# Pair loads split into single tiles, in three rings of one-tile units, in an eight-core graph layer

## The chip, the cores and the metric

The kernel runs on all eight cores of one Trainium2 chip, one launch, each core with an eighth of the users. The metric is the device time of the slowest core in microseconds. Before the change the median of three runs is 185.16 us (184.34 to 185.2).

## The reference

For 10000 users and 10000 items of 128 features, in float32:

```
h   = item_feat @ W_item.T + b_item            # 10000 x 128
n   = relu(layernorm(x))                       # 10000 x 128
out = x + relu(adj @ h + n @ W_user.T + b_user)
```

`adj` is 10000 x 10000, 400 MB, and dense in memory. Each core reads its own 1250 rows of it, 50 MB, and all of `item_feat`, 5 MB.

## The kernel before, in words

A core holds its share of `adj` transposed: 78 tiles of 128 items by 1250 users, and a tail of 16 items. The output is accumulated transposed, 128 features by 1250 users, in three PSUM banks of 416, 418 and 416 columns (`sums`, lines 28 and 181). To keep float32 precision with the faster matmul type, each operand is split in a high part (a rounded copy) and a low part (what the rounding left). A tile then costs nine products: high by high, high by the low part of `h`, low by high, in each of three banks (lines 452 to 475).

The work of a tile goes through four engines, tied by semaphores:

- SP loads the tile from HBM into `a_ring` (line 256). It waits until VectorE has made the low part of the piece that last used the slot.
- ScalarE waits for the load and copies the tile, rounded, into `high_ring` (line 287).
- VectorE subtracts that copy from the tile and writes `low_ring` (line 361). That also frees the slot of `a_ring`.
- TensorE makes the nine products (`multiply_high`, `multiply_low`), and their end frees the slots of `high_ring` and `low_ring`.

What moves through this chain is a piece (lines 38 to 50). The first two tiles are pieces of one tile, then come 29 pieces of two tiles (tiles 2 to 59), then 12 of one tile (60 to 71). The last six tiles are cut by banks instead: for each bank pieces of three tiles, in the last bank of 3, 2 and 1, so that one bank after the other is finished. The three rings have slots of fixed size, big enough for a pair: six for loads, four for high parts, three for low parts (line 52).

The weights of these products, `h`, are made in the same loop. Items come in groups of six tiles. SP loads group g ahead of the piece that holds tile 6g-10 (`LOAD_BEFORE`), TensorE multiplies it ahead of the same piece (`H_BEFORE`), VectorE adds the bias after the piece that holds tile 6g-8 (`BIAS_AFTER`), and ScalarE and VectorE split it after the piece that holds tile 6g-5 (`H_AFTER`, lines 72 to 75). The order on each engine is the program's order: each engine runs one loop over the pieces, and the work of the items, of the layer norm and of the tail hangs at fixed piece numbers (lines 82 to 92). SP issues all loads from one queue in the order of its loop.

Of the kernel before, what the change touches and what calls it, by code (L numbers as in the profile page):

```python
# [19 lines left out]
P = 128  # L20
# [8 lines left out]
BANKS = len(WIDTHS)  # L29
BANK_AT = [sum(WIDTHS[:b]) for b in range(BANKS)]  # L30
END_TILES = 6
PAIRS = (TILES - END_TILES) // 2
SINGLES = (0, *range(PAIRS - 6, PAIRS))

END_CUTS = ((3, 3), (3, 3), (3, 2, 1))
SLOT = -(-max(2 * USERS, END_TILES * max(WIDTHS)) // 16) * 16

Piece = namedtuple("Piece", "tiles banks")
PIECES = []
for pair_ in range(PAIRS):  # L40
    for tiles_ in ((2 * pair_,), (2 * pair_ + 1,)) if pair_ in SINGLES else ((2 * pair_, 2 * pair_ + 1),):
        PIECES.append(Piece(tiles_, tuple(range(BANKS))))
LAST_PIECE = []
for bank_, cuts_ in enumerate(END_CUTS):
    t_ = TILES - END_TILES
# [3 lines left out]
    LAST_PIECE.append(len(PIECES) - 1)  # L49
N_PIECES = len(PIECES)  # L50

A_SLOTS, HIGH_SLOTS, LOW_SLOTS = 6, 4, 3


GROUP_SIZES = (END_TILES,) * (TILES // END_TILES)
# [2 lines left out]
GROUP_PIECE = [next(i for i, piece in enumerate(PIECES) if t in piece.tiles) for t in GROUP_TILE]  # L58
GROUP_OF = [g for g, size in enumerate(GROUP_SIZES) for _ in range(size)]
GROUP_COLS = END_TILES * HID  # L60
LOAD_LEAD, H_LEAD, BIAS_LEAD, SPLIT_LEAD = 10, 10, 8, 5
ITEM_SLOTS, SUM_SLOTS, H_SLOTS = 4, 2, 3


# [14 lines left out]
ROUND = 4  # L79
ROUNDS = -(-XG // ROUND)  # L80

TAIL_LOAD = 5
TAIL_WEIGHTS = 6
TAIL_HIGH = (8, 9)
TAIL_LOW = (9, 11)
TAIL_PRODUCT = 13
STATS_FIRST = 6
DEVIATION = 0
NORMAL = (3, 4, 5)
NORMAL_ROUNDS = (5, 6, 7)  # L90
USER_PRODUCT = 10
WARM = 7


# [8 lines left out]

assert USERS * CORES == N_USER and sum(WIDTHS) == USERS and TAIL <= 32 and BIAS + 2 <= P
assert sum(GROUP_SIZES) == TILES and GROUP_TILE[-1] == TILES - END_TILES
assert len(END_CUTS[-1]) < min(HIGH_SLOTS, LOW_SLOTS + 1)
assert all(sum(cuts) == END_TILES for cuts in END_CUTS)


# [9 lines left out]
def pitch(cols):  # L119
    return -(-cols // 64) * 64  # L120


PIECE_AT = [sum(P * pitch(piece_cols(piece)) for piece in PIECES[:i]) for i in range(N_PIECES + 1)]


def product_cols(piece, tile, b):
# [16 lines left out]
def build(nc, adj_pieces, adj_tail, x_rows, item_groups, first_cols, later_cols, out):  # L143
    ctx = ExitStack()
    with ctx:
# [4 lines left out]
            return ctx.enter_context(nc.semaphore(name))  # L150


        a_ring = sb("a_ring", [P, A_SLOTS * SLOT])
        high_ring = sb("high_ring", [P, HIGH_SLOTS * SLOT], F32R)
        low_ring = sb("low_ring", [P, LOW_SLOTS * SLOT], F32R)

        item_ring = sb("item_ring", [P, ITEM_SLOTS * GROUP_COLS])
        h_sum = sb("h_sum", [P, SUM_SLOTS * GROUP_COLS])
# [29 lines left out]
        later_in = sem("later_in")  # L188
        x_in = sem("x_in")
        item_in = [sem(f"item_in{s}") for s in range(ITEM_SLOTS)]  # L190
        a_in = [sem(f"a_in{s}") for s in range(A_SLOTS)]
        out_stored = sem("out_stored")

        h_multiplied = sem("h_multiplied")
# [30 lines left out]

        block = ctx.enter_context(nc.Block())

        def ring(tensor, slots, i):

            at = i % slots * SLOT  # L230
            return tensor[:, at:at + piece_cols(PIECES[i])]

        def group(tensor, slots, g):
# [14 lines left out]
        @block.sync  # L248
        def _(sp):
            def load_items(g):  # L250
                if g > ITEM_SLOTS:
                    sp.wait_ge(h_multiplied, g - ITEM_SLOTS + 1)
                sp.dma_start(group(item_ring, ITEM_SLOTS, g),  # L253
                             item_groups[g * P:(g + 1) * P, :]).then_inc(item_in[g % ITEM_SLOTS], 16)

            def load_piece(i):
                if i >= A_SLOTS:
                    sp.wait_ge(low_done, i - A_SLOTS + 1)
                cols = piece_cols(PIECES[i])
                source = adj_pieces[PIECE_AT[i]:PIECE_AT[i + 1]].rearrange("(p c) -> p c", p=P)[:, 0:cols]  # L260
                sp.dma_start(ring(a_ring, A_SLOTS, i), source).then_inc(a_in[i % A_SLOTS], 16)  # L261

            sp.dma_start(first[:, :], first_cols).then_inc(first_in, 16)  # L263
            sp.dma_start(xr[:, :], x_rows).then_inc(x_in, 16)  # L264
            sp.dma_start(later[:, :], later_cols).then_inc(later_in, 16)  # L265
            for i in range(N_PIECES):
                for g in range(1, GROUPS):
                    if LOAD_BEFORE[g] == i:
                        load_items(g)
                load_piece(i)  # L270
                if i == TAIL_LOAD:
                    sp.dma_start(tail_raw[:, :], adj_tail).then_inc(tail_in, 16)
            for b in range(BANKS):
                sp.wait_ge(bank_finished, b + 1)
                cols = slice(BANK_AT[b], BANK_AT[b] + WIDTHS[b])
                sp.dma_start(out[:, cols], xo[:, cols]).then_inc(out_stored, 16)
            sp.wait_ge(out_stored, BANKS * 16)

        @block.scalar
        def _(act):  # L280
            def high_h(g):

                act.wait_ge(h_summed, g + 1)
                nc.scalar.activation(group(h_high, H_SLOTS, g), group(h_sum, SUM_SLOTS, g),  # L284
                                     ACT.Copy).then_inc(h_high_done, 1)

            def high_piece(i):
                act.wait_ge(a_in[i % A_SLOTS], (i // A_SLOTS + 1) * 16)
                if i >= HIGH_SLOTS:
                    act.wait_ge(piece_used, i - HIGH_SLOTS + 1)  # L290
                nc.scalar.activation(ring(high_ring, HIGH_SLOTS, i), ring(a_ring, A_SLOTS, i),  # L291
                                     ACT.Copy).then_inc(high_done, 1)


            act.wait_ge(eps_set, 1)
            nc.scalar.activation(std[:, 0:1], eps[:, :], ACT.Sqrt)
            for r in range(ROUNDS):
                cols = round_cols(r)
                act.wait_ge(x_t_done, r + 1)
                nc.scalar.activation(xo[:, cols], sums[r][:, 0:cols.stop - cols.start],  # L300
                                     ACT.Copy).then_inc(x_t_copied, 1)
            high_h(0)
            for i in range(N_PIECES):
                high_piece(i)
# [13 lines left out]
                if i == TAIL_LOW[1]:  # L318

                    act.wait_ge(tail_low_done, 1)  # L320
                    nc.scalar.activation(tail_moving[STACK[3]:STACK[3] + TAIL, :],
                                         tail_moving[STACK[1]:STACK[1] + TAIL, :].bitcast(F32),
                                         ACT.Copy).then_inc(tail_stacked, 1)
                if i == TAIL_WEIGHTS:
                    act.wait_ge(tail_summed, 1)
                    nc.scalar.activation(tail_weights[:, :], tail_sum[:, :], ACT.Copy).then_inc(tail_weights_high, 1)
                for r in range(ROUNDS):
                    cols = round_cols(r)
                    if NORMAL_ROUNDS[r] == i:
# [12 lines left out]

        @block.vector
        def _(dve):
# [15 lines left out]

            def low_piece(i):
                dve.wait_ge(high_done, i + 1)
                if i >= LOW_SLOTS:
                    dve.wait_ge(piece_used, i - LOW_SLOTS + 1)  # L364
                nc.vector.tensor_tensor(ring(low_ring, LOW_SLOTS, i), ring(a_ring, A_SLOTS, i),  # L365
                                        ring(high_ring, HIGH_SLOTS, i).bitcast(F32),
                                        ALU.subtract).then_inc(low_done, 1)

            def finish_bank(b):
# [59 lines left out]
        def _(pe):  # L429
# [22 lines left out]
            def multiply_high(i):  # L452

                piece = PIECES[i]
                g = GROUP_OF[piece.tiles[0]]
                a_high = ring(high_ring, HIGH_SLOTS, i)
                pe.wait_ge(h_high_done, g + 1)
                pe.wait_ge(high_done, i + 1)
                for tile in piece.tiles:
# [7 lines left out]
            def multiply_low(i):  # L467

                piece = PIECES[i]
                a_low = ring(low_ring, LOW_SLOTS, i)  # L470
                pe.wait_ge(low_done, i + 1)
                for tile in piece.tiles:
                    for b in piece.banks:
# [104 lines left out]
```

## Time and profile before

| | |
|---|---|
| median of three runs | 185.16 us (184.34 to 185.2) |
| profiled execution | 185.88 us |
| its slowest core, core 6, first to last instruction | 183.9 us |
| the other cores | 179.7 to 183.1 us |
| moved by DMA on that core | 56.94 MB, 310 GB/s over its span |
| share of 16 DMA engines that the load queue took | 93.1% |

The span is that of the core that ended last; the time of the execution holds 2.0 us more around it. All rows of the trace are from this one execution, and from core 6 unless another is named.

### The profile page before, as it was taken

The numbers are of one execution on the slowest core, as the hardware profiler recorded it, in microseconds if no ns is written. First come the engines' busy times: TensorE is split into PE (matmuls) and PEld (weight loads), VectorE is DVE, ScalarE is ACT, GpSimd is POOL, SyncE is SP. The second block draws the span as 40 slices with busy tenths as digits, with TensorE's granted clock in tenths as the row PEclk, the third lists the DMA queues.
The fourth block names the chain that finished last, engine by engine and source line by source line (L and its number), as shares of the span: only waits on it lengthen the run. The fifth ranks groups of instructions, "written<-read, shape, count | busy, mean of one in ns | idle before, by whom it ended". The sixth has DMA issues, their size and how long they took to land.

```text
span 183.9 us, 2261 instructions; the slowest of 8 cores (179.7 to 183.9 us)
## 1 busy us (share of the span) xinstructions
PE 167.2 (91%) x896; PEld 156.8 (85%) x896; DVE 138.4 (75%) x107; ACT 113.2 (62%) x86; POOL 0.2 (0%) x4
## 2 busy tenths in 40 slices
PE   6638969899999999999999996999989999999993
PEld 4527858798998999988978986999978999999992
DVE  2268079868889789569769677697878899977892
ACT  3063269978796675475566638664466975755750
POOL 0000000000000000000000000000000000000000
PEclk9997999999999999999999999999999999999998
DMA  4899999999999999999999999999999969999922
GB/s 148 206 327 314 335 341 328 343 344 324 347 314 324 367 336 324 339 335 328 346 332 326 334 341 344 343 336 334 332 331 327 314 195 302 313 310 337 391 79 93
DMA packets 9833, 56.94 MB, mean 310 GB/s; under 512 B 1104, under 2 KB 1616, under 8 KB 6112
## 3 DMA queue, kind: packets, MB, share of 16 engines
q1 hardware_dynamic: 9824, 56.81, 93.1%
q8 instruction: 7, 0.11, 0.2%
q14 instruction: 2, 0.02, 0.0%
HBM read 56.16 MB, written 0.64 MB: 309 GB/s over the span
## 4 chain that ended last, share of the span: by engine, by line
DMA 56%; PE 23%; DVE 8%; ACT 6%; SPq 3%; issue 2%; DVEq 0%
DMA a_ring<-adj_pieces 56%; PE sums L449 21%; DVE low_ring L365 8%; ACT high_ring L291 6%; SPq L261 1%; PE h_ps L442 1%; SPq L253 1%; DVE h_sum L350 1%; DVE xo L374 0%; SPq L265 0%; SPq L264 0%; SPq L263 0%; DVEq L364 0%
## 5 line engine op out<-in xcount | busy, mean ns | idle before, releaser
L365 DVE TENSOR_TENSOR low_ring<-a_ring,high_ring 128x2500 fp32r<-128x2500 f32 (+5 forms) x50 | 108.8, 2187 | 33.5 <-ACT high_ring L291 33.0
L291 ACT ACTIVATE high_ring<-a_ring 128x2500 fp32r<-128x2500 f32 (+5 forms) x50 | 91.4, 1834 | 50.8 <-DMA a_ring<-adj_pieces 50.5
L449 PE MATMUL sums<-high_ring,h_high 128*128 128x416 f32 (+1 forms) x234 | 55.1, 363 | 7.2 <-ACT high_ring L291 7.2
L449 PE MATMUL sums<-low_ring,h_high 128*128 128x416 f32 (+1 forms) x234 | 54.4, 362 | 2.1 <-DVE low_ring L365 1.9
L449 PE MATMUL sums<-high_ring,h_low 128*128 128x416 f32 (+1 forms) x234 | 52.9, 354 | 0.0
L449 PEld LDWEIGHTS sums<-high_ring,h_high 128*128 128x128 f32 x234 | 43.1, 191 | 10.0 <-issue 9.4
L449 PEld LDWEIGHTS sums<-low_ring,h_high 128*128 128x128 f32 x234 | 43.3, 191 | 7.2 <-DVE low_ring L365 6.7
L449 PEld LDWEIGHTS sums<-high_ring,h_low 128*128 128x128 f32 x234 | 44.5, 191 | 0.5
L442 PE MATMUL h_ps<-first,item_ring 128*128 128x128 f32 x144 | 17.8, 275 | 0.0
L442 PEld LDWEIGHTS h_ps<-first,item_ring 128*128 128x128 f32 x144 | 17.8, 191 | 0.0
L357 DVE TENSOR_TENSOR h_low<-h_sum,h_high 128x768 fp32r<-128x768 f32 x13 | 12.4, 951 | 0.9 <-ACT h_high L284 0.9
L284 ACT ACTIVATE h_high<-h_sum 128x768 fp32r<-128x768 f32 x13 | 10.9, 839 | 3.0 <-DVE h_sum L350 2.9
L350 DVE TENSOR_TENSOR h_sum<-h_ps,first 128x768 f32<-128x768 f32 x13 | 12.3, 950 | 0.0
L300 ACT ACTIVATE xo<-sums 128x512 f32<-128x512 f32 (+1 forms) x3 | 1.4, 528 | 8.6 <-PE sums L479 8.6
L386 DVE BATCH_NORM_STATS2 stats<-xr 128x6 f32<-128x128 f32 x10 | 2.1, 280 | 6.1 <-DMA xr<-x_rows 6.1
L442 PEld LDWEIGHTS h_ps<-first 128*128 128x128 f32 x12 | 2.6, 330 | 2.0 <-DMA first<-first_cols 2.0
L442 PE MATMUL h_ps<-first 128*128 128x128 f32 x12 | 2.9, 434 | 1.4 <-DMA first<-first_cols 1.4
L339 ACT ACTIVATE xr<-xr,shift,rstd 128x128 f32<-128x128 f32 x10 | 4.1, 480 | 0.0
L485 PE MATMUL aux<-tail_moving 128*128 128x416 f32 x7 | 2.8, 572 | 1.4 <-DVE tail_moving L380 1.4
L485 PEld LDWEIGHTS aux<-tail_moving 128*128 128x128 f32 x7 | 2.1, 324 | 1.5 <-DVE tail_moving L380 1.4
L479 PE MATMUL sums<-later,xr 128*128 128x128 f32 x10 | 1.3, 275 | 1.7 <-DMA later<-later_cols 1.7
L479 PEld LDWEIGHTS sums<-later,xr 128*128 128x128 f32 x10 | 1.1, 140 | 1.9 <-issue 1.9
(29 smaller groups left out, 22.2 us busy)
## 6 DMA issues: line engine op xcount, KB each, us to landing
a_ring<-adj_pieces SPq DMA_DIRECT2D x29, 1250.0 KB, 20.6
a_ring<-adj_pieces SPq DMA_DIRECT2D x14, 625.0 KB, 8.2
item_ring<-item_groups SPq DMA_DIRECT2D x12, 384.0 KB, 21.2
a_ring<-adj_pieces SPq DMA_DIRECT2D x3, 624.0 KB, 9.0
a_ring<-adj_pieces SPq DMA_DIRECT2D x2, 627.0 KB, 8.8
xr<-x_rows SPq DMA_DIRECT2D x1, 640.0 KB, 7.1
first<-first_cols SPq DMA_DIRECT2D x1, 512.0 KB, 4.8
a_ring<-adj_pieces SPq DMA_DIRECT2D x1, 416.0 KB, 8.2
```

What stands on the lines that cost most here:

```text
L253: sp.dma_start(group(item_ring, ITEM_SLOTS, g), item_groups[g * P:(g + 1) * P, :]).then_inc(item_in[g % ITEM_SLOTS], 16)
L284: nc.scalar.activation(group(h_high, H_SLOTS, g), group(h_sum, SUM_SLOTS, g), ACT.Copy).then_inc(h_high_done, 1)
L291: nc.scalar.activation(ring(high_ring, HIGH_SLOTS, i), ring(a_ring, A_SLOTS, i), ACT.Copy).then_inc(high_done, 1)
L339: last = nc.scalar.activation(rows, rows, ACT.Relu, bias=shift[:, g:g + 1], scale=rstd[:, g:g + 1])
L350: nc.vector.tensor_tensor(group(h_sum, SUM_SLOTS, g).rearrange("p (t h) -> p t h", t=n), h_ps[g % 2][:, 0:n * HID].rearrange("p (t h) -> p ...
L357: nc.vector.tensor_tensor(group(h_low, H_SLOTS, g), group(h_sum, SUM_SLOTS, g), group(h_high, H_SLOTS, g).bitcast(F32), ALU.subtract).then ...
L365: nc.vector.tensor_tensor(ring(low_ring, LOW_SLOTS, i), ring(a_ring, A_SLOTS, i), ring(high_ring, HIGH_SLOTS, i).bitcast(F32), ALU.subtrac ...
L386: last = nc.vector.bn_stats(stats[:, g, :], xr[:, g * HID:(g + 1) * HID])
L442: last = nc.tensor.matmul(h_ps[g % 2][:, cols], items[:, cols], w_item, start=True, stop=True)
L449: return nc.tensor.matmul(sums[b][:, 0:WIDTHS[b]], weights[:, at:at + HID], moving[:, lo:hi], start=start, stop=stop)
L479: last = nc.tensor.transpose(to[:, k * P:(k + 1) * P], xr[:, g * HID:(g + 1) * HID], ident)
L485: nc.tensor.matmul(aux[:, 0:WIDTHS[0]], tail_moving[:, 0:P], tail_moving[:, 0:WIDTHS[0]], start=True, stop=True)
```

## The change

All pieces ahead of the last group are one tile. The rings are counted in units of one tile (1264 columns): 12, 8 and 6 in place of 6, 4 and 3 slots of a pair. A piece finds its place by the units ahead of it, and what it waits for is the last piece that used its units. The positions at which other work hangs are rewritten for the new piece numbers; TensorE's product of the items moves from lead 10 to lead 9, so from ahead of the pair that begins with tile 6g-10 to ahead of tile 6g-9. The layout of `adj` in HBM follows the pieces: a partition's row of a load has 5000 bytes where a pair had 10000.

```diff
-PAIRS = (TILES - END_TILES) // 2
-SINGLES = (0, *range(PAIRS - 6, PAIRS))
-SLOT = -(-max(2 * USERS, END_TILES * max(WIDTHS)) // 16) * 16
+UNIT = -(-3 * max(WIDTHS) // 16) * 16
...
-for pair_ in range(PAIRS):
-    for tiles_ in ((2 * pair_,), (2 * pair_ + 1,)) if pair_ in SINGLES else ((2 * pair_, 2 * pair_ + 1),):
-        PIECES.append(Piece(tiles_, tuple(range(BANKS))))
+for tile_ in range(TILES - END_TILES):
+    PIECES.append(Piece((tile_,), tuple(range(BANKS))))
...
-A_SLOTS, HIGH_SLOTS, LOW_SLOTS = 6, 4, 3
+A_UNITS, HIGH_UNITS, LOW_UNITS = 12, 8, 6
...
-LOAD_LEAD, H_LEAD, BIAS_LEAD, SPLIT_LEAD = 10, 10, 8, 5
+LOAD_LEAD, H_LEAD, BIAS_LEAD, SPLIT_LEAD = 10, 9, 8, 5
...
-TAIL_LOAD = 5
-TAIL_WEIGHTS = 6
-TAIL_HIGH = (8, 9)
-TAIL_LOW = (9, 11)
-TAIL_PRODUCT = 13
+TAIL_LOAD = 9
+TAIL_WEIGHTS = 10
+TAIL_HIGH = (14, 16)
+TAIL_LOW = (16, 20)
+TAIL_PRODUCT = 24
...
-NORMAL = (3, 4, 5)
-NORMAL_ROUNDS = (5, 6, 7)
-USER_PRODUCT = 10
+NORMAL = (5, 6, 7)
+NORMAL_ROUNDS = (8, 10, 12)
+USER_PRODUCT = 18
...
+def piece_units(piece):
+
+    return -(-piece_cols(piece) // UNIT)
+
+
+UNIT_AT = [sum(piece_units(piece) for piece in PIECES[:i]) for i in range(N_PIECES + 1)]
...
+def pieces_before(i, units):
+
+    return sum(at < UNIT_AT[i + 1] - units for at in UNIT_AT[:i])
...
-        a_ring = sb("a_ring", [P, A_SLOTS * SLOT])
-        high_ring = sb("high_ring", [P, HIGH_SLOTS * SLOT], F32R)
-        low_ring = sb("low_ring", [P, LOW_SLOTS * SLOT], F32R)
+        a_ring = sb("a_ring", [P, A_UNITS * UNIT])
+        high_ring = sb("high_ring", [P, HIGH_UNITS * UNIT], F32R)
+        low_ring = sb("low_ring", [P, LOW_UNITS * UNIT], F32R)
...
-        def ring(tensor, slots, i):
-
-            at = i % slots * SLOT
+        def ring(tensor, units, i):
+
+            at = UNIT_AT[i] % units * UNIT
             return tensor[:, at:at + piece_cols(PIECES[i])]
...
             def load_piece(i):
-                if i >= A_SLOTS:
-                    sp.wait_ge(low_done, i - A_SLOTS + 1)
+                if pieces_before(i, A_UNITS):
+                    sp.wait_ge(low_done, pieces_before(i, A_UNITS))
...
             def high_piece(i):
-                act.wait_ge(a_in[i % A_SLOTS], (i // A_SLOTS + 1) * 16)
-                if i >= HIGH_SLOTS:
-                    act.wait_ge(piece_used, i - HIGH_SLOTS + 1)
+                act.wait_ge(a_in[i % A_UNITS], (i // A_UNITS + 1) * 16)
+                if pieces_before(i, HIGH_UNITS):
+                    act.wait_ge(piece_used, pieces_before(i, HIGH_UNITS))
...
             def low_piece(i):
                 dve.wait_ge(high_done, i + 1)
-                if i >= LOW_SLOTS:
-                    dve.wait_ge(piece_used, i - LOW_SLOTS + 1)
+                if pieces_before(i, LOW_UNITS):
+                    dve.wait_ge(piece_used, pieces_before(i, LOW_UNITS))
```

## Rows read from the trace of the kernel before

**Rows 1.** The page, busy us (share of the span) and instructions of each engine.

```profile
PE 167.2 (91%) x896; PEld 156.8 (85%) x896; DVE 138.4 (75%) x107; ACT 113.2 (62%) x86; POOL 0.2 (0%) x4
```

**Rows 2.** Core 6 by stretches: us, engines' busy us, last TensorE clock, DMA share, GB/s.

```profile
24.00:140.00 116.00, 111.05 (x599) 103.05 (x600) 93.29 (x49) 78.19 (x55) 0.00 (x0) 1.00 1.00 336
140.00:150.00 10.00, 10.00 (x59) 9.93 (x58) 8.49 (x6) 7.51 (x7) 0.00 (x0) 1.00 0.84 279
150.00:162.00 12.00, 12.00 (x70) 11.90 (x70) 11.90 (x11) 8.05 (x8) 0.00 (x0) 1.00 0.95 294
```

**Rows 3.** The same stretches on core 2.

```profile
24.00:140.00 116.00, 113.15 (x617) 105.03 (x615) 93.67 (x50) 80.12 (x55) 0.00 (x0) 1.00 1.00 335
140.00:150.00 10.00, 9.98 (x56) 9.52 (x57) 8.73 (x7) 6.54 (x6) 0.00 (x0) 1.00 1.00 334
150.00:162.00 12.00, 12.00 (x65) 11.90 (x65) 11.57 (x9) 9.28 (x8) 0.00 (x0) 1.00 1.01 321
```

**Rows 4.** The same stretches on core 3.

```profile
24.00:140.00 116.00, 113.74 (x621) 106.21 (x620) 94.35 (x50) 79.21 (x55) 0.00 (x0) 1.00 1.00 336
140.00:150.00 10.00, 9.79 (x54) 8.80 (x53) 8.73 (x7) 7.52 (x7) 0.00 (x0) 1.00 1.01 335
150.00:162.00 12.00, 12.00 (x67) 11.90 (x67) 11.45 (x10) 8.00 (x7) 0.00 (x0) 1.00 1.01 304
```

**Rows 5.** Waits, engines then SP's queue: us in total, times, longest us.

```profile
ACT high_ring L291 <- DMA a_ring<-adj_pieces: 50.5, 36, 5.9
...
SPq L261 <- DVE low_ring L365: 139.6, 44, 8.5
```

**Rows 6.** ScalarE's timeline: start, us, instruction, idle before and releaser.

```profile
22.00 2.29 ACT L291 ACTIVATE high_ring<-a_ring 128x2500 fp32r<-128x2500 f32 x1 [5.89 <-DMA a_ring<-adj_pieces]
...
142.01 4.83 ACT L291 ACTIVATE high_ring<-a_ring 128x2500 fp32r<-128x2500 f32 x3 [1.18 <-DMA a_ring<-adj_pieces]
...
176.90 1.34 ACT L291 ACTIVATE high_ring<-a_ring 128x832 fp32r<-128x832 f32 x2 [0.56 <-DMA a_ring<-adj_pieces]
```

**Rows 7.** DMA issues: count, KB each, median us from issue to landing.

```profile
a_ring<-adj_pieces SPq DMA_DIRECT2D x29, 1250.0 KB, 20.6
a_ring<-adj_pieces SPq DMA_DIRECT2D x14, 625.0 KB, 8.2
item_ring<-item_groups SPq DMA_DIRECT2D x12, 384.0 KB, 21.2
```

**Rows 8.** The chain that ended last: start, us, what.

```profile
139.27 1.41 PE sums L449 x6
...
153.60 27.37 PE sums L449 x144
```

**Rows 9.** TensorE's timeline: items' product, tile 68's first products, the last six.

```profile
152.10 1.50 PE L442 MATMUL h_ps<-first,item_ring 128*128 128x128 f32 x12
...
163.68 0.73 PE L449 MATMUL sums<-high_ring,h_high 128*128 128x416 f32 x3
...
179.69 1.28 PE L449 MATMUL sums<-low_ring,h_high 128*128 128x416 f32 x6
```

**Rows 10.** VectorE's timeline: its last four low parts.

```profile
175.16 4.26 DVE L365 TENSOR_TENSOR low_ring<-a_ring,high_ring 128x1254 fp32r<-128x1254 f32 x4
```

**Rows 11.** Groups of instructions by shape: count, busy us, mean ns, idle before, releaser.

```profile
L365 DVE TENSOR_TENSOR low_ring<-a_ring,high_ring 128x2500 fp32r<-128x2500 f32 x29 | 80.1, 2762 | 30.5 <-ACT high_ring L291 30.3
L291 ACT ACTIVATE high_ring<-a_ring 128x2500 fp32r<-128x2500 f32 x29 | 66.5, 2295 | 41.8 <-DMA a_ring<-adj_pieces 41.7
...
L449 PE MATMUL sums<-low_ring,h_high 128*128 128x416 f32 x156 | 50.8, 365 | 2.1 <-DVE low_ring L365 1.9
...
L365 DVE TENSOR_TENSOR low_ring<-a_ring,high_ring 128x1250 fp32r<-128x1250 f32 x14 | 20.0, 1455 | 1.2 <-ACT high_ring L291 0.9
...
L291 ACT ACTIVATE high_ring<-a_ring 128x1250 fp32r<-128x1250 f32 x14 | 17.4, 1247 | 5.5 <-DMA a_ring<-adj_pieces 5.3
L357 DVE TENSOR_TENSOR h_low<-h_sum,h_high 128x768 fp32r<-128x768 f32 x13 | 12.4, 951 | 0.9 <-ACT h_high L284 0.9
```

More of the change, by code:

```diff
@@ L105 @@
 assert sum(GROUP_SIZES) == TILES and GROUP_TILE[-1] == TILES - END_TILES
-assert len(END_CUTS[-1]) < min(HIGH_SLOTS, LOW_SLOTS + 1)
+assert len(END_CUTS[-1]) < min(HIGH_UNITS, LOW_UNITS + 1)
 assert all(sum(cuts) == END_TILES for cuts in END_CUTS)
@@ L123 @@
 PIECE_AT = [sum(P * pitch(piece_cols(piece)) for piece in PIECES[:i]) for i in range(N_PIECES + 1)]
+def piece_units(piece):
+    return -(-piece_cols(piece) // UNIT)
+UNIT_AT = [sum(piece_units(piece) for piece in PIECES[:i]) for i in range(N_PIECES + 1)]
+assert all(UNIT_AT[i] % n + piece_units(PIECES[i]) <= n for i in range(N_PIECES) for n in (A_UNITS, HIGH_UNITS, LOW_UNITS))
+def pieces_before(i, units):
+    return sum(at < UNIT_AT[i + 1] - units for at in UNIT_AT[:i])
 def product_cols(piece, tile, b):
@@ L190, in build @@
         item_in = [sem(f"item_in{s}") for s in range(ITEM_SLOTS)]
-        a_in = [sem(f"a_in{s}") for s in range(A_SLOTS)]
+        a_in = [sem(f"a_in{s}") for s in range(A_UNITS)]
         out_stored = sem("out_stored")
@@ L256, in load_piece @@
             def load_piece(i):
-                if i >= A_SLOTS:
-                    sp.wait_ge(low_done, i - A_SLOTS + 1)
+                if pieces_before(i, A_UNITS):
+                    sp.wait_ge(low_done, pieces_before(i, A_UNITS))
                 cols = piece_cols(PIECES[i])
                 source = adj_pieces[PIECE_AT[i]:PIECE_AT[i + 1]].rearrange("(p c) -> p c", p=P)[:, 0:cols]
-                sp.dma_start(ring(a_ring, A_SLOTS, i), source).then_inc(a_in[i % A_SLOTS], 16)
+                sp.dma_start(ring(a_ring, A_UNITS, i), source).then_inc(a_in[i % A_UNITS], 16)
             sp.dma_start(first[:, :], first_cols).then_inc(first_in, 16)
@@ L287, in high_piece @@
             def high_piece(i):
-                act.wait_ge(a_in[i % A_SLOTS], (i // A_SLOTS + 1) * 16)
-                if i >= HIGH_SLOTS:
-                    act.wait_ge(piece_used, i - HIGH_SLOTS + 1)
-                nc.scalar.activation(ring(high_ring, HIGH_SLOTS, i), ring(a_ring, A_SLOTS, i),
+                act.wait_ge(a_in[i % A_UNITS], (i // A_UNITS + 1) * 16)
+                if pieces_before(i, HIGH_UNITS):
+                    act.wait_ge(piece_used, pieces_before(i, HIGH_UNITS))
+                nc.scalar.activation(ring(high_ring, HIGH_UNITS, i), ring(a_ring, A_UNITS, i),
                                      ACT.Copy).then_inc(high_done, 1)
@@ L362, in low_piece @@
                 dve.wait_ge(high_done, i + 1)
-                if i >= LOW_SLOTS:
-                    dve.wait_ge(piece_used, i - LOW_SLOTS + 1)
-                nc.vector.tensor_tensor(ring(low_ring, LOW_SLOTS, i), ring(a_ring, A_SLOTS, i),
-                                        ring(high_ring, HIGH_SLOTS, i).bitcast(F32),
+                if pieces_before(i, LOW_UNITS):
+                    dve.wait_ge(piece_used, pieces_before(i, LOW_UNITS))
+                nc.vector.tensor_tensor(ring(low_ring, LOW_UNITS, i), ring(a_ring, A_UNITS, i),
+                                        ring(high_ring, HIGH_UNITS, i).bitcast(F32),
                                         ALU.subtract).then_inc(low_done, 1)
@@ L455, in multiply_high @@
                 g = GROUP_OF[piece.tiles[0]]
-                a_high = ring(high_ring, HIGH_SLOTS, i)
+                a_high = ring(high_ring, HIGH_UNITS, i)
                 pe.wait_ge(h_high_done, g + 1)
@@ L469, in multiply_low @@
                 piece = PIECES[i]
-                a_low = ring(low_ring, LOW_SLOTS, i)
+                a_low = ring(low_ring, LOW_UNITS, i)
                 pe.wait_ge(low_done, i + 1)
```

## Prediction

> **What bounds the kernel now.** I read the share of each engine first, then the DMA rate by stretches, then the landings, then the chain at the end. Busy shares first: TensorE is busy 91% of the span, VectorE 75%, ScalarE 62% [rows 1]. No share decides alone, so the second view is the DMA rate. From 24 to 140 us, the stretch of pairs, the 16 DMA engines of the profiled core are busy without a gap (share 1.00) at 336 GB/s [rows 2], and the two cores of another pair show 335 and 336 [rows 3, 4]. ScalarE waits for these loads before 36 of its instructions, 50.5 us in all [rows 5]. That is a kernel fed by its loads: while pairs run, nothing but a faster supply shortens it.
>
> The third view is when loads land, which is not when bytes move. A load counts as landed when the last of its engines is done. The copy that waited for the pair of tiles 2 and 3 starts at 22.00 us, and the one for tiles 58 and 59, 28 pairs later, at 142.01 [rows 6]: 4.29 us a pair. In that time 28 loads of 1250 KB landed and, at one for three pairs, nine loads of items of 384 KB [rows 7], 39.4 MB in 120.0 us or 328 GB/s. The engines moved 336. So the landings fall behind the bytes by some 2.9 us by 142 us: some DMA engines lag, and each load waits for them.
>
> Then comes the dip. From 140 to 150 us this core's share is 0.84, and 0.95 from 150 to 162 [rows 2]: loads are now single tiles, six slots hold half of what they held, SP waits for freed slots (139.6 us in all, over the whole run [rows 5]), and DMA engines that are ahead run dry. It looks like 3 us to be had. The landings say otherwise: from 142.01 to 176.90 [rows 6] there landed twelve single tiles, the last group but for its last piece (six tiles less a third) and one load of items: 17.67 times 625 KB and 384 KB [rows 7], 11.7 MB in 34.9 us, 335 GB/s. So landings came faster across the dip than before it. While the leading engines stand still, the late ones catch up, and the late ones decide.
>
> Last, the end. From 139.27 us to 180.97 TensorE works in one unbroken chain of products, 27.4 us of it in one piece [rows 8], and the last six products, the low parts of the last bank, run from 179.69 to 180.97 [rows 9], although VectorE had finished its last low part at 175.16 + 4.26 = 179.42 [rows 10]. TensorE is a little behind there.
>
> **The change, part by part.** *Instructions.* 29 pairs become 58 single tiles. On ScalarE a pair costs 2295 ns and two singles 2 x 1247, so 0.20 us more for each, 5.8 us in all; on VectorE 2762 against 2 x 1455, 0.15 us each, 4.3 us in all [rows 11]. Both lie in the idle time of these engines ahead of these very instructions in the pairs' stretch, 41.8 and 30.5 us [rows 11]; were that cover gone, VectorE would need about 1.46 us a tile and 1.9 us a group of six (two instructions of 0.95), 10.6 us for six tiles, where loads give 12.9 (three times 4.29). I cost both at nothing. TensorE runs as many products as before: from the items' product at 152.10 us over six single tiles to the next tile's first product at 163.68 it takes 11.6 us [rows 9], still under 12.9. SP issues 29 more loads; against 139.6 us of waiting [rows 5] that costs nothing.
>
> *The three rings* hold as many tiles as before while pairs run (12, 8 and 6), and twice as many where single tiles ran. The first 12 tiles now go out without a wait, where ten did. Nothing starves at the start, as the share from 24 us on is already 1.00 [rows 2].
>
> *The order of the item work.* TensorE's products for a group stand one tile later, ahead of tile 6g-9 instead of the pair that begins with 6g-10, and VectorE's bias add stands one tile earlier, after tile 6g-8 instead of after the pair. So VectorE may now wait for TensorE where it had a pair's slack. Queued behind it are its own low parts, and for those wait TensorE and SP's next load. A load takes 20.6 us from issue to landing [rows 7], so a wait of a few us leaves the DMA queue filled, and TensorE in that time has two tiles in hand: nothing. Without that cover it would cost the wait itself, twelve times.
>
> *Supply in the pairs' stretch.* Rows of 10000 bytes become rows of 5000, loads of 1250 KB become loads of 625. What that does to the rate is not shown for a full queue, so I bound it. The near end: cores 2 and 3 carried almost only single tiles from 140 to 150 us, at 334 and 335 GB/s and share 1.00 and 1.01, against 335 and 336 with pairs [rows 3, 4]: no loss. The far end: 150 to 162 us, share 1.01 on both, 321 and 304 [rows 3, 4]; over the 22 us the two average (326.9 + 318.1)/2 = 322.5, which is 3.9% below 335.5. Over the 116 us of pairs that is 0 to 4.5 us. I take a quarter of the way, 1.0% or **+1.1 us**, since in the first of these stretches the queue is still as full as the new ring will keep it. A gain I exclude: the bytes are the same, and with the share at 1.00 the DMA engines have no idle time to fill.
> For the same question, rows first: the pair of cores 2 and 3 takes 671 GB/s together at full share [rows 3, 4]. The Trainium skill, HBM Reference, Specifications, says that two cores share about 716 GB/s of one memory; by it the memory and not the size of a load sets the rate. By that rule alone the supply term is 0 and the sum is -1.2 us, 184.0 us.
>
> *Supply after 140 us.* The dip goes, with it the catching up. By the landings I take 0: at 328 GB/s the 11.7 MB would have taken 35.7 us instead of 34.9, +0.8 us; if the leading engines' idle time were all gained, the core would have moved 22 x 336 = 7.39 MB from 140 to 162 us instead of 2.79 + 3.53 = 6.32 [rows 2], which is 3.2 us. Ends: -3.2 and +0.8.
>
> *The end.* A single tile is copied 1.05 us sooner than a pair (2295 - 1247 ns [rows 11]), and the first tile of a pair lands half of 4.29 us sooner. So the chain that runs unbroken from 139 us could start 3.2 us sooner, and TensorE is caught up at the end. Then only one product of 0.37 us [rows 11] follows VectorE's last low part: 179.42 + 0.37 = 179.8 instead of 180.97, **-1.2 us** (the other end is 0, if TensorE is as late as now).
>
> Sum: +1.1 + 0 - 1.2 = -0.1 us on the profiled execution (185.88 us, of which 183.9 are its span), 185.8. That execution stood 0.4% above the median of 185.16; carried over, 185.1 us.
>
> **The rivals.** *A. The dip was a loss, and singles cost no rate.* For it: the share of 0.84, and the 140 to 150 us rows of cores 2 and 3. Against it: landings of 335 GB/s across the dip. Supply would give 3.2 us and the end 1.2, but the unbroken chain of TensorE can start only 3.2 us sooner, so -3.2 us: 182.0.
> *B. Half-size loads are slower all along.* The place is the 58 tiles from 24 to 140 us; the price is 1.2 us for each per cent of rate. At the 3.9% of both stretches it is +4.5, with the end's -1.2 it is +3.3 us: 188.4. It decides for slower from 1.8% on (1.2 to pay back the end, 0.9 beyond). For it: 150 to 162 us, where share is full and the rate still 4 to 9% lower. Against it: 140 to 150 us.
> The Trainium skill, DMA: Bandwidth & Descriptors, section Bandwidth, speaks for this rival: it asks for loads of at least 1 MiB and fits a fixed 2 us to each transfer. Hung one behind the other, 29 more loads would by that make 58 us; that loads queue with no gap (share 1.00 [rows 2]) shows these 2 us hidden, whereas the lower rate from 150 us on agrees with the rule.
> *C. VectorE's bias add waits for TensorE* and the low parts come late. For it: its slack shrinks from a pair to a tile. Against it: the loads queued for 20 us cover it. Were the cover missing in the first two groups, while the queue fills, it would cost twice an items' product of 1.5 us [rows 9], with the end's -1.2 that is +1.8 us: 187.0.
>
> **How the numbers follow.** A measurement here tells 0.5%, 0.9 us, from no change. The forecast, the same within 0.9 us, has 0.37. Faster by more has 0.34: rival A has most of that, and the rest is the forecast with the supply term near 0 (184.0). Slower has 0.29: rival B 0.26, rival C 0.03. The predicted time is 185.1 us. The range runs from A's 182.0 to 187.9, which takes in B up to a loss of 3.5%. The forecast's own range is 184.2 to 186.1.
>
> **What would show it.** Right: 24 to 140 us at 330 to 334 GB/s with share 1.00; no dip after 140 us, yet a last landing within 1 us of now; the share falling in the last 5 us instead, as late engines finish alone; TensorE's last products less than half a us behind VectorE. Wrong towards A: the last copy of ScalarE 2 us or more sooner. Wrong towards B: 24 to 140 us below 329. A bias add that waits for TensorE over 2 us in most groups, with low parts late behind it, would be C.

## The result and the profile after

| | before | after |
|---|---|---|
| median | 184.75 us (183.95 to 185.2) | 188.63 us (188.01 to 189.17) |
| ratio | | 1.0198, 95% interval 1.0158 to 1.0237 |
| profiled execution | 185.88 us | 189.17 us |
| its slowest core | core 6, 183.9 us | core 7, 187.4 us |
| the eight cores, middle | 181.3 us | 184.9 us |

The change costs 3.9 us between the medians, 3.3 us between the two profiled executions, and about 3.6 us on the core in the middle, so it is not one core's mishap. Executions below that were disturbed (one each of e1, f3 and f4, two of the four of s3, three of the kernel before) stand in the medians in us but not in the ratios, and of those profiled (s3, f3) no rows are used.

The page of the kernel after: first the share of each engine, answering to [rows 1], then what DMA moved.

```profile
PE 172.3 (92%) x896; PEld 156.5 (83%) x896; DVE 142.4 (76%) x136; ACT 118.2 (63%) x115; POOL 0.2 (0%) x4
...
DMA packets 14012, 56.96 MB, mean 304 GB/s; under 512 B 1568, under 2 KB 2080, under 8 KB 14000
```

The engines' shares are within two points of what they were. The second line is the one to stay at. The same line of the page of before:

```profile
DMA packets 9833, 56.94 MB, mean 310 GB/s; under 512 B 1104, under 2 KB 1616, under 8 KB 6112
```

The same bytes take 14012 packets in place of 9833. The 58 tiles that were in pairs give 58 x 128 rows of 5000 bytes in place of 29 x 128 of 10000, 3712 rows more; 29 more loads bring 464 more small packets, 16 for each.

The DMA rate by stretches, core 7 (columns as in [rows 2]: us, busy time of five engines, granted clock, DMA share, GB/s):

```profile
24.00:140.00 116.00, 111.75 (x602) 102.13 (x601) 93.90 (x74) 80.49 (x80) 0.00 (x0) 1.00 1.00 328
140.00:150.00 10.00, 9.34 (x52) 8.48 (x52) 7.64 (x6) 6.47 (x6) 0.00 (x0) 1.00 1.00 336
150.00:162.00 12.00, 11.72 (x65) 10.73 (x64) 10.02 (x9) 8.34 (x8) 0.00 (x0) 1.00 1.01 327
...
172.00:176.00 4.00, 4.00 (x22) 3.54 (x21) 3.11 (x3) 2.91 (x3) 0.00 (x0) 1.00 0.81 283
176.00:180.00 4.00, 4.00 (x21) 3.60 (x20) 3.90 (x4) 3.48 (x4) 0.00 (x0) 1.00 0.21 79
```

In the stretch that held pairs the DMA engines are as busy as before and move 328 GB/s where they moved 336. All eight cores agree: 327 to 330 after, mean 328.4, against 335 to 337 before, mean 335.9. The dip of 140 to 162 us is gone on the slowest core, and on core 6 too (0.99 and 1.01); the share falls at the very end instead. Read the second line with care: in that one window of 10 us this core is back at 336, with the same kind of loads as in the line above it.

Core 2 has no dip in either kernel, so its bytes can be added up without one. The same view of it, after:

```profile
24.00:140.00 116.00, 111.65 (x611) 103.95 (x609) 94.56 (x75) 81.84 (x80) 0.00 (x0) 1.00 1.00 328
140.00:150.00 10.00, 8.97 (x47) 8.16 (x45) 7.67 (x7) 6.10 (x6) 0.00 (x0) 1.00 1.00 336
150.00:162.00 12.00, 11.67 (x62) 10.59 (x63) 9.66 (x8) 7.87 (x7) 0.00 (x0) 1.00 1.00 324
```

From 24 to 162 us it moved 38.05 + 3.36 + 3.89 = 45.30 MB; before it moved 116 us at 335, 10 at 334 and 12 at 321 GB/s [rows 3], 46.05 MB. The first stretch alone is 0.81 MB short, 2.5 us at 328 GB/s; the other two make 0.06 good. Its span grew from 181.1 to 184.7 us, so these bytes are not all of it.

The waits of the kernel after on core 7 (us in all, times, the longest):

```profile
ACT high_ring L302 <- DMA a_ring<-adj_pieces: 47.2, 59, 3.2
...
DVE h_sum L361 <- PE h_ps L453: 0.5, 1, 0.5
...
SPq L272 <- DVE low_ring L376: 58.0, 44, 4.5
```

And the timeline of its end (start, us, engine, line, operation; in brackets the idle time ahead of it):

```profile
173.92 1.25 ACT L302 ACTIVATE high_ring<-a_ring 128x1248 fp32r<-128x1248 f32 x1 [0.78 <-DMA a_ring<-adj_pieces]
175.47 1.25 ACT L302 ACTIVATE high_ring<-a_ring 128x1254 fp32r<-128x1254 f32 x1 [0.31 <-DMA a_ring<-adj_pieces]
177.01 1.26 ACT L302 ACTIVATE high_ring<-a_ring 128x1254 fp32r<-128x1254 f32 x1 [0.29 <-DMA a_ring<-adj_pieces]
178.51 2.48 ACT L302 ACTIVATE high_ring<-a_ring 128x1248 fp32r<-128x1248 f32 x3 [0.23 <-DMA a_ring<-adj_pieces]
...
178.64 4.26 DVE L376 TENSOR_TENSOR low_ring<-a_ring,high_ring 128x1254 fp32r<-128x1254 f32 x4
...
183.10 1.30 PE L460 MATMUL sums<-low_ring,h_high 128*128 128x416 f32 x6
```

ScalarE still waits for loads (47.2 us against 50.5 [rows 5]), SP far less for freed units (58.0 against 139.6), and VectorE's bias add waited for TensorE once, 0.5 us. The last four low parts of VectorE are the same instructions as in [rows 10], and end at 182.90 instead of 179.42, 3.48 us later. TensorE's last products end at 184.40 instead of 180.97 [rows 9]: it stands 1.5 us behind VectorE, as it did. The end of the chain that ended last (start, us, what):

```profile
168.31 1.26 ACT high_ring L302
...
169.71 1.37 PE sums L460 x6
...
171.11 13.31 PE sums L460 x66
```

TensorE's products run without a break from 169.71 us, behind a tile that had just landed, where they ran from 139.27 before [rows 8].

ScalarE's copies of tiles 3 and 59 on core 7 say when the time was lost, as both waited for their load:

```profile
22.00 1.25 ACT L302 ACTIVATE high_ring<-a_ring 128x1250 fp32r<-128x1250 f32 x1 [0.90 <-DMA a_ring<-adj_pieces]
...
145.37 1.25 ACT L302 ACTIVATE high_ring<-a_ring 128x1250 fp32r<-128x1250 f32 x1 [0.26 <-DMA a_ring<-adj_pieces]
```

Before, on core 6, the copy of tiles 2 and 3 started at 22.00 as well, and that of tiles 58 and 59 at 142.01 [rows 6]. So 3.36 of the 3.48 us are lost by tile 59, in the stretch that held pairs. In the mean of the eight cores tile 59's copy starts 3.1 us later (142.5 against 139.4).

### The profile page after: what moved, and what is told of

The parts are those of the page before. It is cut to its first block, busy times and chain, and to the rows that moved or that the text cites. A ratio compares the mean times of both kernels' runs of the same rounds, so it can differ in the third digit from the quotient of the medians.

```text
span 187.4 us, 2428 instructions; the slowest of 8 cores (184.6 to 187.4 us)
## 1 busy us (share of the span) xinstructions
PE 172.3 (92%) x896; PEld 156.5 (83%) x896; DVE 142.4 (76%) x136; ACT 118.2 (63%) x115; POOL 0.2 (0%) x4
## 2 busy tenths in 40 slices
DMA packets 14012, 56.96 MB, mean 304 GB/s; under 512 B 1568, under 2 KB 2080, under 8 KB 14000
## 4 chain that ended last, share of the span: by engine, by line
DMA 57%; PE 20%; ACT 9%; DVE 7%; issue 4%; SPq 2%; DVEq 0%; ACTq 0%
DMA a_ring<-adj_pieces 57%; PE sums L460 16%; ACT high_ring L302 7%; DVE low_ring L376 5%; ACT xr L350 2%; PE h_ps L453 1%; PE sums L529 1%; DVE h_sum L361 1%; SPq L272 1%; DVE tail_moving L430 1%; PE aux L490 1%; SPq L264 1%; ACT h_high L295 0%; DVE xo L385 0%; SPq L276 0%
## 5 line engine op out<-in xcount | busy, mean ns | idle before, releaser
L376 DVE TENSOR_TENSOR low_ring<-a_ring,high_ring 128x1250 fp32r<-128x1250 f32 (+3 forms) x79 | 113.0, 1441 | 31.9 <-ACT high_ring L302 30.9
L302 ACT ACTIVATE high_ring<-a_ring 128x1250 fp32r<-128x1250 f32 (+3 forms) x79 | 97.1, 1235 | 48.8 <-DMA a_ring<-adj_pieces 47.2
L460 PE MATMUL sums<-high_ring,h_high 128*128 128x416 f32 (+1 forms) x234 | 60.4, 366 | 6.5 <-ACT high_ring L302 6.3
L460 PE MATMUL sums<-low_ring,h_high 128*128 128x416 f32 (+1 forms) x234 | 60.1, 366 | 1.4 <-DVE low_ring L376 1.0
L460 PE MATMUL sums<-high_ring,h_low 128*128 128x416 f32 (+1 forms) x234 | 57.8, 354 | 0.0
L460 PEld LDWEIGHTS sums<-high_ring,h_high 128*128 128x128 f32 x234 | 42.2, 191 | 11.6 <-issue 11.0
L460 PEld LDWEIGHTS sums<-low_ring,h_high 128*128 128x128 f32 x234 | 42.6, 191 | 9.4 <-DVE low_ring L376 8.8
L490 PE MATMUL sums<-later,xr 128*128 128x128 f32 x10 | 2.4, 424 | 1.8 <-DMA later<-later_cols 1.8
L490 PEld LDWEIGHTS sums<-later,xr 128*128 128x128 f32 x10 | 2.0, 226 | 2.1 <-issue 2.1
L342 ACT ACTIVATE user_t<-aux 128x512 f32<-128x512 f32 (+1 forms) x3 | 1.6, 528 | 3.3 <-PE aux L490 3.3
```

The lines of the kernel that those rows point to most:

```text
L302: nc.scalar.activation(ring(high_ring, HIGH_UNITS, i), ring(a_ring, A_UNITS, i), ACT.Copy).then_inc(high_done, 1)
L376: nc.vector.tensor_tensor(ring(low_ring, LOW_UNITS, i), ring(a_ring, A_UNITS, i), ring(high_ring, HIGH_UNITS, i).bitcast(F32), ALU.subtrac ...
L460: return nc.tensor.matmul(sums[b][:, 0:WIDTHS[b]], weights[:, at:at + HID], moving[:, lo:hi], start=start, stop=stop)
L490: last = nc.tensor.transpose(to[:, k * P:(k + 1) * P], xr[:, g * HID:(g + 1) * HID], ident)
```

## The experiments

All but s1 come from one source that can load in chunks other than those it works in; rings are counted in units of a tile throughout. Ratios are against the kernel before, run on the same chip. The cuts of code are shortened, with each run's values put in.

```diff
-for tile_ in range(TILES - END_TILES):
-    PIECES.append(Piece((tile_,), tuple(range(BANKS))))
+WORK, LOAD = 1, 1
+for tiles_ in chunks(WORK):
+    PIECES.append(Piece(tiles_, tuple(range(BANKS))))
...
+LOADS = [Piece(t, tuple(range(BANKS))) for t in chunks(LOAD)] + [p for p in PIECES if p.tiles[-1] >= TILES - END_TILES]
```

`chunks(n)` cuts tiles 2 to 59 into chunks of n; the rest stays as it was. With 1, 1 it is the changed kernel; what hangs at piece numbers follows `WORK`.

### Loads or work

**e1**, `WORK, LOAD = 1, 2`: pairs are loaded, single tiles worked on.

> The changed kernel with one part undone: tiles 2 to 59 are loaded as pairs again (rows of 10000 bytes, 29 loads fewer), all work stays in single tiles and the rings in units of one tile. Theory 'supply' (the 2% come from slower loads of half the size): DMA rate from 24 to 140 us back at 335 to 336 GB/s from 328, time 2.3 to 4 us under the changed kernel, within 0.7% of the kernel before (184 to 186.5 us). Theory 'work' (one-tile instructions or the bias add that waits cause it): rate may stay near 328, time stays within 1 us of the changed kernel, 188 to 189.

183.91 us, ratio 0.9982 (0.9948 to 1.0016).

**e2**, `WORK, LOAD = 2, 1`: single tiles are loaded, pairs worked on.

> The other half: ScalarE, VectorE and TensorE work in pairs on tiles 2 to 59 as before, with the positions of before, but each pair comes in two loads of one tile. Theory 'supply': 328 GB/s from 24 to 140 us and 188 to 190 us, as slow as the changed kernel or a little slower, since a pair's work starts later. Theory 'work': 335 GB/s and 184 to 186 us.

186.89 us, ratio 1.015 (1.0088 to 1.0211).

The window of core 2 in e1:

```profile
24.00:140.00 116.00, 113.23 (x624) 106.04 (x623) 95.83 (x78) 82.04 (x83) 0.00 (x0) 1.00 1.00 338
```

and in e2:

```profile
24.00:140.00 116.00, 114.07 (x610) 104.88 (x609) 92.09 (x50) 78.04 (x54) 0.00 (x0) 0.99 1.00 330
```

The loss goes with the loads. Single-tile work on pair loads, with the counts of the changed kernel on ScalarE (115 instructions) and VectorE (136), costs nothing that shows.

### The rings and the dip

**e4**, `WORK, LOAD = 2, 2`: only the rings are those of the change, so up to twelve single tiles are in flight at the end, and the dip should go while the rate stays.

> Pairs in loads and work for tiles 2 to 59, singles around them as before; only the rings are counted in units, so that twelve single tiles are in flight at the end instead of six. It tests by itself whether the dip after 140 us was a loss. By the prediction (the dip only lets late DMA engines catch up): share near 1.00 from 140 to 162 us, and a time within 1 us of the kernel before, 184 to 186; the share falls in the last 8 us instead. If the dip was a loss: 2 to 3.2 us faster, 181.5 to 183.

184.08 us, ratio 0.9997 (0.9966 to 1.0029). The windows of its core 2:

```profile
24.00:140.00 116.00, 113.30 (x620) 106.18 (x619) 94.14 (x50) 78.77 (x55) 0.00 (x0) 1.00 1.00 338
140.00:150.00 10.00, 9.21 (x52) 8.45 (x51) 8.50 (x6) 8.15 (x7) 0.00 (x0) 1.00 0.99 339
150.00:162.00 12.00, 12.00 (x67) 11.88 (x66) 12.00 (x11) 8.26 (x8) 0.00 (x0) 1.00 1.01 334
...
172.00:176.00 4.00, 4.00 (x23) 3.96 (x22) 3.69 (x4) 2.48 (x3) 0.00 (x0) 1.00 0.18 69
```

No core dips, and nothing is won. By 162 us this core has moved 39.21 + 3.39 + 4.01 = 46.6 MB, 1.3 MB more than core 6 of before (38.98 + 2.79 + 3.53 = 45.3 [rows 2]). The idle DMA time only stands elsewhere, at the end (0.18 from 172 us on, where core 6 of before has 0.78). In the profiled execution of before the two cores with the deepest dip, 6 and 4 (0.84 and 0.94), were also the last to end; but without the dip the times are the same, to some 0.3%. So the dip was not a loss.

### The load or its rows

A single-tile load is smaller, and it has shorter rows. **e3** keeps the loads of 1250 KB (`WORK, LOAD = 2, 2`) and lays the two tiles of a partition apart in memory, so that each row of 10000 bytes is fetched as two of 5000:

```diff
-source = flat.rearrange("(p c) -> p c", p=P)[:, 0:piece_cols(load)]
+source = flat.rearrange("(p t c) -> p t c", p=P, t=2)[:, :, 0:USERS]
+target = target.rearrange("p (t c) -> p t c", t=2)
```

> Pairs in loads and work, rings in units; as many loads as before, but each partition's 10000 bytes of a load are fetched as two rows of 5000 bytes (the tiles stand apart in memory). It parts two readings of 'supply'. If the size of a row costs the rate: 328 GB/s from 24 to 140 us, 187.5 to 189.5 us. If the number of loads costs it: 335 GB/s, 184 to 186 us.

186.30 us, ratio 1.0115 (1.006 to 1.017), which is between the two things expected. Its packets, from the page:

```profile
DMA packets 13545, 56.94 MB, mean 309 GB/s; under 512 B 1104, under 2 KB 1616, under 8 KB 13536
```

The window of its core 2:

```profile
24.00:140.00 116.00, 112.36 (x608) 103.52 (x606) 91.90 (x50) 78.71 (x54) 0.00 (x0) 1.00 1.00 332
```

13545 is 9833 + 3712, with the same 1104 small packets: e3 adds the rows (with 120 bytes between the two in memory) and nothing else, and the rate falls to 332 GB/s.

To see how much of the change this is, the changed kernel, e2 and e3 ran once more side by side (**f2**, **f3**, **f4**), with more executions.

> The changed kernel beside the next two on one chip: 1.019 of the kernel before (1.016 to 1.022). The question is what stands between its 1.9% and the 1.15% that rows of 5000 bytes alone cost.

> Pairs in work, single loads. If the number of loads costs rate beside the rows: 1 to 2 GB/s under the next run from 24 to 140 us and 0.3 to 0.5% slower than it. If only the rows cost: equal to the next run within 0.2%. And if work in single tiles costs nothing, equal to the changed kernel within 0.2%; the first pair of runs said 0.4% under it.

> Pairs in loads and work, rows of 5000 bytes: 1.0115 of the kernel before and 332 GB/s as the first time, if rows are the larger part; equal to the changed kernel within 0.3% if the first difference was chance.

f2, the change: 187.61 us, 1.0157 (1.013 to 1.0184). f3, single loads with pair work: 187.85 us, 1.0165 (1.0132 to 1.0199). f4, pair loads with rows of 5000: 187.39 us, 1.0143 (1.0103 to 1.0182). The window of core 2 in f2:

```profile
24.00:140.00 116.00, 111.19 (x600) 102.53 (x600) 93.84 (x75) 80.76 (x80) 0.00 (x0) 1.00 1.00 328
```

and in f4:

```profile
24.00:140.00 116.00, 113.17 (x609) 103.14 (x608) 92.50 (x50) 77.92 (x54) 0.00 (x0) 1.00 1.00 330
```

By their times the three can't be told apart: pair loads with the short rows cost 1.4%, the change 1.6%. The rates tell a little more in the mean of the eight cores, each from one execution. With rows of 5000 bytes, loads of pairs move 330.5 GB/s (f4) and single loads 328.8 (f2); the first time it was 332.1 (e3) against 330.6 (e2), where pairs with rows of 10000 moved 337.6 (e4). So the rows take the larger part, 5.5 of 7.0 GB/s, and the 29 loads more, or the 464 small packets that come with them, some 0.5%.

### How the rate goes with the row

Side by side: the changed kernel again (**r1**), the same with each row of 5000 bytes cut in two of 2500 (**r2**, the edit of e3 on single tiles), and loads of four tiles, rows of 20000 bytes, from tile 4 on with single-tile work (**r3**, `WORK, LOAD = 1, 4`).

> The changed kernel once more (its loads written through the same helper as the other experiments), beside the others on one chip. Theory: 1.5 to 2.2% slower than the kernel before, 24 to 140 us some 7 GB/s below it. It says how much of the change the two halves tried so far (pairs in work with single loads, +1.5%; pair loads with rows of 5000 bytes, +1.15%) leave over.

> The changed kernel with each row of 5000 bytes fetched as two of 2500, in the same number of loads. Theory 'a fixed time for each row': from 337.6 GB/s with rows of 10000 to 332.1 with rows of 5000 in as many loads, 10000 bytes went from 473.9 to 481.8 ns on an engine, 8 ns for one more row; two more rows give 16 ns more, so from about 330 to about 320 GB/s from 24 to 140 us and 3 to 5 us over the changed kernel (1.035 to 1.045 of the kernel before). Theory 'the memory sets the rate whatever the rows are, and the first halving cost something else': rate unchanged near 329, time within 0.5% of the changed kernel.

> Work in single tiles, loads of four tiles (rows of 20000 bytes) from tile 4 to 59, in the ring of twelve units. 'A fixed time for each row' gives 4 ns less for 10000 bytes than pairs, some 340 GB/s from 24 to 140 us and 0.5 to 1% less time than the kernel before, unless a load of four tiles, landing every 8 us, leaves TensorE waiting or the ring of three such loads runs dry: then the share falls below 0.98 and the time is that of the kernel before or more.

| row in bytes | run | us | ratio | 24 to 140 us, core 2 |
|---|---|---|---|---|
| 2500 | r2 | 192.49 | 1.0466 (1.0427 to 1.0506) | 317 GB/s |
| 5000 | r1 | 187.59 | 1.0193 (1.0152 to 1.0234) | 330 GB/s |
| 10000 | e1 | 183.91 | 0.9982 (0.9948 to 1.0016) | 338 GB/s |
| 20000 | r3 | 186.06 | 1.0129 (1.0095 to 1.0163) | 336 GB/s |

The row of e1 comes from the first runs, on another chip. The window of core 2 in r2:

```profile
24.00:140.00 116.00, 110.03 (x582) 98.70 (x582) 90.29 (x72) 78.19 (x78) 0.00 (x0) 1.00 1.01 317
```

and in r3:

```profile
24.00:140.00 116.00, 109.56 (x585) 102.55 (x583) 90.51 (x72) 77.71 (x80) 0.00 (x0) 0.97 1.00 336
```

One of 16 engines at a sixteenth of these rates needs 473 ns for 10000 bytes in one row (338), 485 in two (330) and 505 in four (317): 10 to 12 ns for each row that is added. The first of these steps holds the price of more loads too; by e3's 332 GB/s (482 ns) it is 9. The times say the same: e3 adds 3712 rows, 232 for an engine, and costs 1.15 to 1.43% of 184 us, 2.1 to 2.6 us, 9 to 11 ns a row. Beyond 10000 bytes nothing more shows: the eight cores of r3 lie at 336 to 339, those of e1 at 337 to 338.

The Trainium skill, DMA: Bandwidth & Descriptors, section Bandwidth, tells in its part on small descriptors of a fixed overhead for each packet. The runs agree in kind, up to rows of 10000 bytes; that it is the same overhead no run shows.

Quads move bytes as fast as pairs, and yet lose 1.3%. The end of the chain of waits on r3's slowest core, core 1, shows that TensorE is late:

```profile
143.96 10.24 PE sums L515 x54
154.20 1.34 PE h_ps L508 x12
155.54 25.68 PE sums L515 x135
181.24 0.59 DVE xo L440
```

From 143.96 us on TensorE works without a break to the end, and this core's DMA share is 0.13 already from 172 us on. The loads are done and TensorE has work left. It fell behind at the start. ScalarE's copies of tiles 4 and 5 and the window of 24 to 40 us, core 1 of r3:

```profile
28.64 2.38 ACT L357 ACTIVATE high_ring<-a_ring 128x1250 fp32r<-128x1250 f32 x2 [4.77 <-DMA a_ring<-adj_pieces]
...
24.00:40.00 16.00, 12.72 (x63) 11.75 (x62) 9.64 (x9) 11.15 (x18) 0.00 (x0) 0.89 1.02 346
```

and the same of e1, with pair loads and the same work:

```profile
25.36 2.38 ACT L357 ACTIVATE high_ring<-a_ring 128x1250 fp32r<-128x1250 f32 x2
...
24.00:40.00 16.00, 15.75 (x89) 14.08 (x89) 13.95 (x12) 14.30 (x21) 0.00 (x0) 1.00 1.00 344
```

Behind the first load of four tiles the copy comes 3.3 us later than behind e1's pair, and TensorE makes 63 products in this window instead of 89. It waits 3.3 us for the copy; from 30 to 34 us its granted clock is then 0.61 and 0.53, near the lower of its two levels (1.2 of 2.4 GHz), where e1's is 1.00 throughout. On all cores it is busy 11.5 to 12.7 us of the 16, where e1's are busy 15.7 to 16.0. From 40 to 160 us the two are alike (118.1 and 118.4 us busy on core 1). So the loss of r3 lies in its first big load; whether big loads further on cost anything was not tried by itself.

### The loads alone

**s1** leaves out all work, so its output stays zero; items, `x` and the tail are not loaded either. It loads pairs first and single tiles after them, and a load waits only for the landing of the one whose place it takes.

> Loads alone: no work at all (the output stays zero, items, x and tails are not loaded); SP loads tiles 0 to 39 as pairs with rows of 10000 bytes and tiles 40 to 77 as single tiles with rows of 5000, in a ring of twelve tiles, each load waiting only for the landing of the one whose place it takes. It measures the disputed rate by itself. Theory 'rows': about 338 GB/s from 10 to 60 us and about 330 from 90 to 135, on all cores, share 1.00 in both. If the loss needs the work of the engines beside it: the same rate in both stretches.

162.97 us in one execution. The windows of core 2, where the columns of idle engines are missing (us, VectorE, GpSimd, clock, share, GB/s); up to 68 us these are pairs, from 90 us on single tiles:

```profile
10.00:30.00 20.00, 0.00 (x0) 0.00 (x0) 1.00 1.00 326
30.00:68.00 38.00, 0.00 (x0) 0.00 (x0) 1.00 1.00 341
10.00:60.00 50.00, 0.00 (x0) 0.00 (x0) 1.00 1.00 335
90.00:135.00 45.00, 0.00 (x0) 0.00 (x0) 1.00 1.00 330
```

Over the eight cores it is 332 to 336 against 330 to 332 (the last two lines): a smaller difference than I looked for. The first two show why. The first 20 us of the pairs run at 323 to 329 on all cores; after that pairs reach 335 to 341. The loss is there with no engine working beside the loads, so it needs no contention with their work; its size is better read in the full kernels.

### What did not tell

**r4** is the changed kernel with at most six tiles in the ring from tile 60 on, where before had six slots, to see whether the deep ring of small loads costs at the end.

```diff
+depth = 6 if LOADS[n].tiles[0] >= 60 else A_UNITS
```

> The changed kernel, but from tile 60 on a load waits until no more than six tiles are in the load ring, as in the kernel before. It asks whether the missing dip costs the changed kernel its end. If late DMA engines that catch up in the dip save time: 0.7 to 2 us faster than the changed kernel. If it is neutral, as it was with pairs (1.000 with the dip and without): within 0.6 us of it.

186.44 us, 1.015 (1.0106 to 1.0194), against 1.0193 of r1 beside it. The intervals overlap: 0.4% less, not resolved. The limit also makes SP stand still once, 10.5 us on core 6, where r1's longest wait there is 3.9.

**s2** is e1 with the limit of r4, meant to be the loads of before with single-tile work.

> The loads of the kernel before (pairs for tiles 2 to 59, no more than six tiles in the ring from tile 60 on), all work in single tiles. From the run with pair loads and single work (0.998) and the 0.6% that the short ring at the end gave the changed kernel: 0.992 of the kernel before, 182.5 us. If the short ring only mends what single loads spoil: 0.998, the same.

186.06 us, 1.0082 (1.0052 to 1.0112): a miss of my own making. Before held six pieces, the limit holds six tiles, so SP stands still when pairs fill the ring:

```profile
SPq L326 <- DVE low_ring L431: 141.0, 40, 15.2
```

This is core 6, with one wait of 15.2 us; it moves 297 GB/s from 140 to 150 us, and core 2, with 14.9, moves 288, where core 2 of e1 moved 333. I read this as the price of a ring cut too early, since e1 had shown single-tile work free.

**s3** was to separate the number of loads from the rows: each pair in two loads, of partitions 0 to 63 and 64 to 127, rows still of 10000 bytes.

```diff
-sp.dma_start(target, source).then_inc(a_in[n % A_UNITS], 16)
+sp.dma_start(target[0:64, :], source[0:64, :]).then_inc(a_in[n % A_UNITS], 16)
+sp.dma_start(target[64:P, :], source[64:P, :]).then_inc(a_in_upper[n % A_UNITS], 16)
```

> Pairs in work, rings in units; each pair comes in two loads, one for partitions 0 to 63 and one for 64 to 127, so that there are as many loads, of 625 KB, as in the changed kernel, but rows of 10000 bytes. Theory 'rows': 337 GB/s from 24 to 140 us, 184 us, 0.997 to 1.003 of the kernel before. If the number or the size of loads matters: 331 to 335 GB/s, 1.004 to 1.015.

240.98 us in the median of four, which lie between 233 and 252; the ratio, 1.2684 (1.2617 to 1.2752), goes by the lower two. Something else took over, what it is stays open, and so it separates nothing.

**f1** loads pairs through to tile 71, with single-tile work: the version that the findings point to.

> A version meant to beat both: work in single tiles, units of one tile, and loads in pairs from tile 2 to 71 instead of 2 to 59. Six pairs more at rows of 10000 bytes, 12 tiles of 1.9 us at 2% more rate, give some 0.4 us under the run with pair loads and single work (0.998): 0.995 to 0.998 of the kernel before. If the tail is TensorE's and not the supply's, no change from 0.998.

184.68 us, 1.0005 (0.9977 to 1.0032). It repairs the change; that it would beat the kernel before, as I expected, did not come.

## Why the prediction was wrong

It forecast no change at 185.1 us, with 187.9 as its upper end; the change made it 2% slower, 188.63 us. By its steps:

- **Supply in the pairs' stretch, +1.1 us: this step failed.** The bounds (0 to 3.9%) held the truth, the choice a quarter of the way did not. Measured were 328.4 GB/s against 335.9 in the mean of the cores, 2.2%, which is 2.6 us of the 116; by the landings it is 3.4 on the slowest cores. I leaned on 10 us in which cores 2 and 3 carried single tiles without loss. After the change the same 10 us read 336 on core 2 and on core 7, and 328 on core 3, while the 116 us ahead of them read 328 on all three. Over the eight cores this window now lies between 322 and 337. It scatters by more than the effect; the window behind it (321 and 304) was as good a witness, and I let it count for little.
- **What the price was put on.** I named rows and loads together as the suspects and priced them as one; e3 and f2 to f4 show that it is mostly the rows. Where I weighed the two rules, the trace now decides. The Trainium skill, HBM Reference, Specifications, has two cores share about 716 GB/s; taken as the limit whatever the load, as I took it, that would have made the loss 0. 338 against 330 GB/s a core disagrees. By the Trainium skill, DMA: Bandwidth & Descriptors, section Bandwidth, loads should be 1 MiB or more. The sign agrees, yet e3's loads of 1250 KB are slow too, so in this kernel the rows decide most. The fixed 2 us to each transfer that I set beside this rule stands in the Trainium skill under another heading of that page, Anatomy of one DMA, as a fit for loads that GpSimd issues; here SP issues them, and no run shows it.
- **Supply after 140 us, 0: held.** e4 shows that the dip cost nothing (0.3% to either side); rival A's -3.2 us was not there to be had. From tile 59 on the changed kernel loses 0.1 us more on the slowest cores, and 0.4 in the mean of the eight.
- **The end, -1.2 us: this step failed as well, it came as 0.** I said TensorE would be caught up, and it was, at 169.71 us, but not to the end. The last pieces land fast, since the DMA engines that are still busy then move more each (283 GB/s at a share of 0.81 and 79 at 0.21, so 349 and 376 at a full share, against 328), and ScalarE copies them at 173.92, 175.47, 177.01 and 178.51 us, 1.5 us apart. A tile of nine products needs about 1.7 (the 11.6 us for six tiles and one group's item product of 1.5, which I had worked out from [rows 9], leave that). So TensorE falls behind at the end by itself, as much as before.
- **Instructions, rings, bias add, 0: held.** e1 has the work and the rings of the change at -0.2%, e4 the rings alone at 0.0%, each with 0.3% to either side; the bias add waited 0.5 us in all, so rival C did not come. ScalarE and VectorE were busy 5.0 and 4.0 us longer (5.8 and 4.3 in the prediction).
- **Rival B happened**, at 2.2% instead of its 3.9%, and without the 1.2 us that it counted on from the end.

With the two steps put right the sum is +2.6 on 185.88, 188.5; the profiled execution took 189.17. Some 0.7 us are left, and 1.3 between the medians. On the slowest cores the landings account for it: with their 3.4 the sum is 189.3. Why the landings lost more than the bytes did stays open, and so do the mechanism that makes a row cost 10 ns, what in the number of loads takes its 0.5%, and what the deep ring adds at the end (r4's 0.4%).

## What to carry to other kernels

In a stream that keeps the DMA engines full, count rows before loads: the packets on the page (3712 more, some 10 ns each, over 16 engines) give the size of this loss. Work can be cut finer than loads at no price that shows, so leave the loads' rows long, but keep the first loads small: r3's first load of four tiles left TensorE short of work. And don't price a rate from 10 us of trace where the effect sought is 2%: take a long stretch, and all cores.

## What the runs showed that I had not expected

- Rows of 5000 bytes are not long enough: 330 against 338 GB/s at 10000 and 317 at 2500, with the share of busy DMA time at 1.00 in all of them. A share of 1.00 says that the engines have work, not that they move bytes as fast as they can.
- Two loads of 64 partitions in place of one of 128, with the same bytes and rows, took 27% longer (s3). The Trainium skill, DMA: Bandwidth & Descriptors, in its Rules for kernel authors, advises against splitting a transfer in partition halves, as both halves use the same engines; here it was not only no help.
- DMA engines that run dry for a while can cost nothing, as in the dip (e4, 0.9997 without it). That the loads wait for the slowest of the sixteen anyway is how the prediction read the landings (328 GB/s against 336 moved); no run tried that by itself.
